# Message rows turned by pairs of f32 products that add in PSUM, in place of an addition on Pool and a transpose

## The chip, the core and the metric

The kernel runs on one NeuronCore of a Trainium2 chip. The metric is the device time of one execution in microseconds (us). Three runs of the kernel before gave 8523.1, 8536.45 and 8539.18 us; the median is 8536.45 us.

The engines are named as in the profile: PE is TensorE, DVE is VectorE, ACT is ScalarE, POOL is GpSimd, and SP is SyncE, which only issues transfers here. PEld is TensorE's loading of weights, which overlaps its matmuls.

## The reference

Two layers of a graph network run on 6250 nodes (160 values each) and 200000 edges sorted by destination. Layer 0, which the change touches, is an attention layer. For each edge it starts with a message, the sum of a row of one node table and a row of another:

```python
msg_s = (s_n @ Ws_src)[src] + (s_n @ Ws_dst)[dst]
msg_v = einsum('ncx,cd->ndx', v_n, Wv_src)[src] + einsum('ncx,cd->ndx', v_n, Wv_dst)[dst]
w1 = rbf @ W_rbf
m1_s, m1_v = cg_tp(msg_s, msg_v, y0, y1, w1[...], ...)
```

The message (64 scalars and 32 vectors of three) is multiplied by weights that depend on the edge (`cg_tp`, a tensor product), goes through further products to logits and values, and the values are summed over each destination node with softmax weights. Layer 1 is a second pass over the same edges and isn't touched. All of it is computed in f32.

## The kernel before

The two projected node tables (`src_tab`, `dst_tab`) lie in HBM, 160 values a row. The edges are handled in 391 groups of 512, a group being four tiles of 128 edges. Every engine has its own program, written out by hand: a `step` for each group, run by `schedule` (the first two groups and the last ones written out, a loop over pairs of groups between them). Semaphores alone order the engines against each other. Buffers come in pairs, chosen by `slot`, the parity of the group.

What a group goes through, with the lines that the profile names:

- **Pool** copies the group's indices (L721), gathers four tiles of source rows and four of destination rows by indirect DMAs (L727), adds the two into `msg` (L737), and multiplies the edge features by the edge's geometry into `edge` (L744, two inputs in SBUF). In step g it adds group g+2, takes the indices of group g+4, gathers two tiles of that, forms the edge product of group g+2, and gathers the other two tiles.
- **TensorE**, in step g: first pair of edge products (L774); sum of the products of group g-2 (L809); second pair of edge products (L774); projection of the sums (L818); spreading of the logits (L798); message products (L785, most of them); turning of the softmax weights (L803); the last of the message products (L785); and the turning of group g+1's message rows (L780): four tiles, columns 0 to 127 into one PSUM bank and columns 32 to 159 into another, eight transposes of 128 x 128.
- **ScalarE** copies the turned rows out of PSUM into `turned_low` and `turned_high` (L903) and, behind that in its queue, widens the logits (L918). It also does the nonlinear functions.
- **VectorE** multiplies edge products by turned rows into `blocks` (L1037, two with `turned_low` and two with `turned_high`), which the message products read. Further on in a group it raises the running maxima, forms the second tensor product, and ends with `gated` (L1141, two inputs in SBUF), just ahead of the next group's `blocks`.
- **SyncE** loads edge features, geometry and destination rows for the coming groups; its load of features for group g+4 waits for the edge product of group g+2.

Twelve further windows, for groups whose edges reach many destination nodes, go through L798, L803, L809 and L818 again, near the end of the loop.

Of the kernel before, what the change touches and what calls it, by code (L numbers as in the profile page):

```python
# [16 lines left out]
ALU = mybir.AluOpType  # L17
# [3 lines left out]
P = 128  # L21
N_NODES, N_EDGES = 6250, 200000
CS, CV, NB, HEADS, AS, AV = 64, 32, 16, 4, 16, 8
D = CS + 3 * CV
TILES = 4
# [487 lines left out]


def group_of(ap, g):

    return ap[g] if isinstance(g, int) else ap[bass.ds(g, 1)].squeeze(0)

def layer0(nc, ctx, A, K):
# [3 lines left out]
    s = {n: ctx.enter_context(nc.semaphore("l0_" + n)) for n in (  # L523
        "edge0", "edge1", "edge_y0", "edge_y1", "dst0", "dst1", "got0", "got1", "indexed", "summed", "scaled",
        "turned", "turned_copied", "weighed", "block_done", "message", "message_s", "tanh", "scalars", "leaky", "vector",
# [5 lines left out]
    with ExitStack() as sx:  # L531
        def tmp(name, shape, dt=F32):
            return sx.enter_context(nc.sbuf_tensor(name, shape, dt))
# [81 lines left out]
        got_dst = [tmp(f"got_dst{i}", [P, TILES, D]) for i in range(2)]  # L615
        msg = [tmp(f"msg{i}", [P, TILES, D]) for i in range(2)]
        edge = [tmp(f"edge{i}", [P, GE]) for i in range(2)]
# [57 lines left out]
        with nc.Block() as block:  # L675
# [38 lines left out]
            @block.gpsimd  # L714
            def _(pool):
                def wait(sm, value):

                    wait_apart(pool, sm, value, s["tick"])

                def take_idx(g, slot):  # L720
                    pool.tensor_copy(idx[slot][:], idx_all[:, bass.ds(g, 1), :].rearrange("p a c -> p (a c)")).then_inc(s["indexed"], 1)  # L721
                    wait(s["indexed"], g + 1)

                def gather(slot, tiles):
                    for t in tiles:
                        for buf, table, c in ((got_src, src_tab, t), (got_dst, dst_tab, TILES + t)):
                            pool.indirect_dma_start(  # L727
                                out=buf[slot][:, t, :], out_offset=None, in_=table[:, :],
                                in_offset=bass.IndirectOffsetOnAxis(ap=idx[slot][:, c:c + 1], axis=0)
                            ).then_inc(s[f"got{slot}"], 16)  # L730

                def add_message(g, slot, use, first):
                    wait(s[f"got{slot}"], use * 128 + 128)
                    if not first:
                        wait(s["turned"], g * 2 - 2)
                        wait(s["weighed"], g * 4 - 5)
                    pool.tensor_tensor(msg[slot][:], got_src[slot][:], got_dst[slot][:], ALU.add).then_inc(s["summed"], 1)  # L737

                def scale_edge(g, slot, use, first):
                    wait(s[f"edge{slot}"], use * 48 + 48)  # L740
                    if not first:
                        wait(s["weighed"], g * 4 - 4)
                        wait(s["message"], g - 1)
                    pool.tensor_tensor(edge[slot][:], rbf8[slot][:], y8[slot][:], ALU.mult).then_inc(s["scaled"], 1)  # L744

                def step(g, slot, use, now, mid, late):
                    if isinstance(g, int) and g + 2 >= NG:
                        return
                    further = not (isinstance(g, int) and g + 4 >= NG)
                    add_message(g + 2, slot, use + 1, False)  # L750
                    if further:
                        take_idx(g + 4, slot)
                        wait(s["summed"], g + 3)
                        gather(slot, (0, 1))
                    scale_edge(g + 2, slot, use + 1, False)
                    if further:
                        gather(slot, (2, 3))

                for first in range(2):
                    take_idx(first, first)  # L760
                    gather(first, range(TILES))
                for first in range(2):
                    add_message(first, first, 0, True)
                    scale_edge(first, first, 0, True)
                    take_idx(first + 2, first)
                    wait(s["summed"], first + 1)
                    gather(first, range(TILES))
                schedule(step, 2)(pool)

            @block.tensor  # L770
            def _(pe):
# [5 lines left out]
                def turn_message(slot, half):  # L777
                    c = (slice(0, P), slice(32, D))[half]
                    for t in range(TILES):
                        last = nc.tensor.transpose(pT[:, 512 * half + P * t:512 * half + P * t + P], msg[slot][:, t, c], ident[:])  # L780
                    last.then_inc(s["turned"], 1)
# [40 lines left out]
                def step(g, slot, use, now, mid, late):  # L822
# [58 lines left out]
                    if now and not last_group(g):  # L881
                        pe.wait_ge(s["summed"], g + 2)
                        if mid:
# [6 lines left out]
                        turn_message(other, 1)  # L890
                pe.wait_ge(s["summed"], 1)
                turn_message(0, 0)
# [993 lines left out]
```

## Time and profile before

The profiled execution took 8513.05 us, its span from first to last instruction 8511.2 us.

| | value |
|---|---|
| median of three runs | 8536.45 us |
| profiled execution, span | 8513.05 us, 8511.2 us |
| TensorE busy over the span | 7397.5 us (87%) |
| TensorE weight loads | 5774.9 us (68%) |
| VectorE busy | 7051.6 us (83%) |
| ScalarE busy | 3333.9 us (39%) |
| Pool busy | 5783.2 us (68%) |
| mean granted TensorE clock | 0.906 |
| layer 0's edge loop, first and last turning of message rows | 320.7 and 5971.8 us |

Layer 0's edge loop fills about two thirds of the span. Shares over the whole span mix it with the node stages and with layer 1, so what the loop is worth is read from stretches inside it. In a timeline a row merges neighbouring instructions of one line on one engine: its first column is the start, its second the time from the start of the first to the end of the last. Ends of matmuls are modelled, so the distance from one row's start to the next row's start is the safer measure of a block on TensorE. In brackets stands how long the engine was idle ahead of the row, and what ended that ("issue" is time in which the engine waited for nothing that the profile shows).

### The profile page before, as it was taken

How to read it: one execution, taken by the hardware profiler on the slowest of the kernel's cores; microseconds unless marked ns; L12 is line 12 of the kernel's file. 1: busy time of each engine (PE TensorE's matmuls, PEld its weight loads, DVE VectorE, ACT ScalarE, POOL GpSimd, SP SyncE). 2: the span in 40 equal slices, each digit the busy share in tenths (PEclk: the TensorE clock that was granted, in tenths of full speed). 3: DMA queues.
4: the chain of work that ended last, by engine and by line, in shares of the span. 5: the costliest groups of instructions: out<-in, count | busy, mean ns of one | idle time of the engine just before them, and what ended most of it. 6: DMA issues, size and time to landing. Idle time of an engine off the chain costs nothing. (4 is left out here: it accounts for less than half of the span.)

```text
span 8511.2 us, 227004 instructions
## 1 busy us (share of the span) xinstructions
PE 7397.5 (87%) x64208; PEld 5774.9 (68%) x64209; DVE 7051.6 (83%) x17670; ACT 3333.9 (39%) x8767; POOL 5783.2 (68%) x5894
## 2 busy tenths in 40 slices
PE   2599999999999999999999999878867777777777
PEld 1488888788888888888888888766644444444445
DVE  4699999999999999999999999766448888888884
ACT  1244444444444444444444444333223333333333
POOL 0477777777777777777777777654007777777772
PEclk8799999999999999999999999988657777777788
DMA  4344444444444444444444444322003333333331
GB/s 53 78 101 103 102 101 101 102 101 102 101 102 102 102 101 103 102 101 101 103 101 102 101 102 102 85 66 58 9 17 74 73 74 73 74 73 73 73 74 43
DMA packets 616629, 725.62 MB, mean 85 GB/s; under 512 B 284133, under 2 KB 390885, under 8 KB 616574
## 3 DMA queue, kind: packets, MB, share of 16 engines
q0 software_dynamic: 225408, 385.00, 20.5%
q1 hardware_dynamic: 391165, 339.92, 15.5%
q8 instruction: 30, 0.49, 0.0%
q14 instruction: 26, 0.21, 0.0%
HBM read 708.40 MB, written 16.06 MB: 85 GB/s over the span
## 5 line engine op out<-in xcount | busy, mean ns | idle before, releaser
L785 PE MATMUL bank_pair<-w_msg,blocks 128*128 128x160 f32 (+2 forms) x15640 | 2080.5, 288 | 85.5 <-DVE blocks L1037 48.7
L785 PEld LDWEIGHTS bank_pair<-w_msg,blocks 128*128 128x128 f32 x15640 | 1974.6, 192 | 177.3 <-DVE blocks L1037 176.9
L727 POOL DMA_INDIRECT got_src<-src_tab,idx x1564 | 1609.8, 1029 | 659.3 <-POOL idx L721 358.5
L1518 POOL DMA_INDIRECT gotf<-f_tab,idx x1568 | 1512.3, 964 | 517.1 <-issue 372.0
L727 POOL DMA_INDIRECT got_dst<-dst_tab,idx x1564 | 1491.2, 953 | 529.1 <-issue 479.7
L809 PEld LDWEIGHTS bank_pair<-weights_t,product 128*128 128x128 f32 x12896 | 1497.2, 195 | 309.8 <-issue 295.5
L809 PE MATMUL bank_pair<-weights_t,product 128*128 128x128 f32 x12896 | 1574.0, 281 | 9.4 <-ACT weights_t L939 8.2
L774 PE MATMUL bank_pair<-edge,w_edge 64*128 64x512 f32 x3128 | 884.8, 642 | 10.1 <-DVE blocks L1037 10.1
L1548 PE MATMUL bank_pair<-w_fc,hid 64*128 64x192 f32 x3136 | 443.5, 409 | 453.2 <-DVE val L1685 444.4
L1554 PE MATMUL bank_pair<-val,to_node 128*64 128x193 f32 x6272 | 831.5, 424 | 2.9 <-DVE total L1692 1.7
L946 ACT ACTIVATE rl<-bank_pair 128x256 f32<-128x256 f32 x391 | 150.2, 384 | 1738.7 <-PE bank_pair L785 1738.7
L1554 PEld LDWEIGHTS bank_pair<-val,to_node 128*64 128x64 f32 x6272 | 529.7, 174 | 314.4 <-issue 198.7
L1548 PEld LDWEIGHTS bank_pair<-w_fc,hid 64*128 64x128 f32 x3136 | 307.9, 225 | 631.3 <-issue 331.8
L1624 ACT ACTIVATE val<-pre,y_edge 128x160 f32<-128x160 f32 x1568 | 543.1, 417 | 468.2 <-DVE pre L1667 428.3
L907 ACT ACTIVATE product<-gated,y_edge 128x96 f32<-128x96 f32 x1564 | 458.0, 363 | 526.9 <-DVE gated L1141 526.7
L744 POOL TENSOR_TENSOR edge<-rbf,y 128x512 f32<-128x512 f32 x391 | 501.7, 1283 | 198.6 <-PE bank_pair L785 191.2
L737 POOL TENSOR_TENSOR msg<-got_src,got_dst 128x640 f32<-128x640 f32 x391 | 606.7, 1552 | 14.2 <-PE bank_pair L774 7.1
L1005 DVE SCALAR_TENSOR_TENSOR sums<-sums,factors,win_scaled 128x41 f32 x806 | 454.8, 603 | 92.9 <-DVE win_scaled L998 92.6
L1037 DVE TENSOR_TENSOR blocks<-bank_pair,turned_low 128x512 f32<-128x512 f32 x782 | 500.8, 680 | 32.8 <-PE bank_pair L774 28.2
L1037 DVE TENSOR_TENSOR blocks<-bank_pair,turned_high 128x512 f32<-128x512 f32 x782 | 502.7, 684 | 24.7 <-PE bank_pair L774 20.3
L1060 DVE TENSOR_TENSOR product<-gated,y_edge 128x1024 f32<-128x1024 f32 x391 | 476.2, 1218 | 0.0
L780 PE MATMUL bank_pair<-ident,msg 128*128 128x128 f32 x3128 | 406.3, 273 | 51.0 <-POOL msg L737 51.0
(286 smaller groups left out, 11871.6 us busy)
## 6 DMA issues: line engine op xcount, KB each, us to landing
rbf<-in_rbf SPq DMA_DIRECT2D x391, 256.0 KB
dst_bc<-in_dst_rows SPq DMA_DIRECT2D x391, 256.0 KB
y<-in_y SPq DMA_DIRECT2D x391, 128.0 KB
y<-in_y SPq DMA_DIRECT2D x391, 96.0 KB
gotf<-f_tab,idx POOLq DMA_INDIRECT x1568
got_src<-src_tab,idx POOLq DMA_INDIRECT x1564
got_dst<-dst_tab,idx POOLq DMA_INDIRECT x1564
rbf<-in_rbf SPq DMA_DIRECT2D x392, 32.0 KB
```

The lines of the kernel that those rows point to most:

```text
L727: pool.indirect_dma_start(out=buf[slot][:, t, :], out_offset=None, in_=table[:, :], in_offset=bass.IndirectOffsetOnAxis(ap=idx[slot][:, c: ...
L737: pool.tensor_tensor(msg[slot][:], got_src[slot][:], got_dst[slot][:], ALU.add).then_inc(s["summed"], 1)
L744: pool.tensor_tensor(edge[slot][:], rbf8[slot][:], y8[slot][:], ALU.mult).then_inc(s["scaled"], 1)
L774: nc.tensor.matmul(ebank[half], w_edge[r, pair, :], weigh.operand[r, :], start=True, stop=True).then_inc(s["weighed"], 1)
L785: return nc.tensor.matmul(to, blocks[rows, k, P * t:P * t + P], w_msg[rows, c0:c1], start=start, stop=stop)
L809: last = nc.tensor.matmul(sum_bank[:, P * b:P * b + P], product[slot][:, t, b, :], weights_t[:, t, :], start=t == 0, stop=t == TILES - 1)
L1037: dve.tensor_tensor(blocks[:, k, :], ebank[k % 2], (turned_low, turned_high)[k // 2][:], ALU.mult).then_inc(s["block_done"], 1)
L1060: dve.tensor_tensor(to[:, :, :, 0:CS], gated[:, :, 0:CS].unsqueeze(2).broadcast_to(by_s), y[:, :, 0:4].unsqueeze(3).broadcast_to(by_s), AL ...
L1518: pool.indirect_dma_start(out=got[k][:, t, :], out_offset=None, in_=f_tab[:, :], in_offset=bass.IndirectOffsetOnAxis(ap=idx[k][:, t:t + 1] ...
L1548: last = nc.tensor.matmul(weights[k % 2][:, t, 0:192], hid[k % 2][r, P * (t % 2):P * (t % 2) + P], K["w_fc2"][r, :], start=True, stop=True)
L1554: last = nc.tensor.matmul(win[half][WIN * side:WIN * side + WIN, :], nodes, val[k][:, t, HALF1 * side:HALF1 * side + HALF1], start=start, ...
L1624: last = nc.scalar.activation(val[k][:, t, 0:D], pre[:, t, 0:D], ACT.Copy, scale=y_edge[k][:, t, 0:1])
```

## The change

The addition on Pool, its semaphore `summed` and the two buffers `msg` are gone. TensorE multiplies the gathered source rows by the identity into a PSUM tile, and then the destination rows by the identity into the same tile, where they add up. Pool's step now waits for group g+1's gathers to land, copies the indices of group g+3 and forms group g+2's edge product; then it waits until group g+1's rows have been turned (both halves), and gathers all four tiles of group g+3 into the buffers that this frees. TensorE's turning waits for the gathers themselves.

```diff
-        msg = [tmp(f"msg{i}", [P, TILES, D]) for i in range(2)]
...
                 def step(g, slot, use, now, mid, late):
-                    if isinstance(g, int) and g + 2 >= NG:
-                        return
-                    further = not (isinstance(g, int) and g + 4 >= NG)
-                    add_message(g + 2, slot, use + 1, False)
+                    other = 1 - slot
+                    further = not (isinstance(g, int) and g + 3 >= NG)
                     if further:
-                        take_idx(g + 4, slot)
-                        wait(s["summed"], g + 3)
-                        gather(slot, (0, 1))
-                    scale_edge(g + 2, slot, use + 1, False)
+                        wait(s[f"got{other}"], next_use(slot, use) * 128 + 128)
+                        take_idx(g + 3, other)
+                    if not (isinstance(g, int) and g + 2 >= NG):
+                        scale_edge(g + 2, slot, use + 1, False)
                     if further:
-                        gather(slot, (2, 3))
+                        wait(s["turned"], g * 2 + 4)
+                        wait(s["indexed"], g + 4)
+                        gather(other, range(TILES))
 
                 for first in range(2):
                     take_idx(first, first)
+                    wait(s["indexed"], first + 1)
                     gather(first, range(TILES))
                 for first in range(2):
-                    add_message(first, first, 0, True)
                     scale_edge(first, first, 0, True)
-                    take_idx(first + 2, first)
-                    wait(s["summed"], first + 1)
-                    gather(first, range(TILES))
+                wait(s["got0"], 128)
+                take_idx(2, 0)
+                wait(s["turned"], 2)
+                wait(s["indexed"], 3)
+                gather(0, range(TILES))
                 schedule(step, 2)(pool)
...
                 def turn_message(slot, half):
                     c = (slice(0, P), slice(32, D))[half]
                     for t in range(TILES):
-                        last = nc.tensor.transpose(pT[:, 512 * half + P * t:512 * half + P * t + P], msg[slot][:, t, c], ident[:])
+                        to = pT[:, 512 * half + P * t:512 * half + P * t + P]
+                        nc.tensor.matmul(to, got_src[slot][:, t, c], ident[:], start=True, stop=False)
+                        last = nc.tensor.matmul(to, got_dst[slot][:, t, c], ident[:], start=False, stop=True)
                     last.then_inc(s["turned"], 1)
...
                     if now and not last_group(g):
-                        pe.wait_ge(s["summed"], g + 2)
+                        pe.wait_ge(s[f"got{other}"], next_use(slot, use) * 128 + 128)
...
-                pe.wait_ge(s["summed"], 1)
+                pe.wait_ge(s["got0"], 128)
                 turn_message(0, 0)
```

`next_use(slot, use)` is the use count of the other slot's next group: `use` for slot 0, `use + 1` for slot 1.

## Rows read from the trace of the kernel before

**Rows 1.** Busy time by stage: length, PE, PEld, DVE, ACT, POOL, clock, DMA share, GB/s.

```profile
4000.00:5000.00 1000.00, 964.97 (x9175) 805.09 (x9174) 919.19 (x2365) 441.70 (x1072) 777.84 (x787) 1.00 0.42 102
```

**Rows 2.** Timeline of TensorE over one group: start, length, line, operation, count.

```profile
3004.87 1.04 PE L780 MATMUL bank_pair<-ident,msg 128*128 128x128 f32 x8
3005.84 1.13 PE L774 MATMUL bank_pair<-edge,w_edge 64*128 64x512 f32 x4
3006.90 3.84 PE L809 MATMUL bank_pair<-weights_t,product 128*128 128x128 f32 x32
3010.67 1.13 PE L774 MATMUL bank_pair<-edge,w_edge 64*128 64x512 f32 x4
3011.73 0.46 PE L818 MATMUL bank_pair<-w_val,held 128*32 128x41 f32 x32
3012.42 0.63 PE L798 MATMUL bank_pair<-ident,logits_wide 128*128 128x128 f32 x4 [0.23 <-issue]
3013.17 4.45 PE L785 MATMUL bank_pair<-w_msg,blocks 128*128 128x160 f32 x34
3017.53 0.65 PE L803 MATMUL bank_pair<-ident,weights 128*128 128x128 f32 x4
3018.02 0.83 PE L785 MATMUL bank_pair<-w_msg,blocks 128*128 128x128 f32 x6
3018.69 1.04 PE L780 MATMUL bank_pair<-ident,msg 128*128 128x128 f32 x8
```

**Rows 3.** Waits of TensorE, 1000 to 5000 us: total us, times, longest us.

```profile
PE bank_pair L785 <- DVE blocks L1037: 26.1, 41, 0.9
PE bank_pair L803 <- ACT weights L958: 9.3, 21, 0.5
PE bank_pair L774 <- DVE blocks L1037: 4.8, 20, 0.2
```

**Rows 4.** Timeline at the end of the loop, the last two turnings.

```profile
5957.38 1.04 PE L780 MATMUL bank_pair<-ident,msg 128*128 128x128 f32 x8
...
5971.15 1.04 PE L780 MATMUL bank_pair<-ident,msg 128*128 128x128 f32 x8
```

**Rows 5.** Costliest groups of the page: count, busy us, mean ns, idle before.

```profile
L785 PE MATMUL bank_pair<-w_msg,blocks 128*128 128x160 f32 (+2 forms) x15640 | 2080.5, 288 | 85.5 <-DVE blocks L1037 48.7
...
L809 PE MATMUL bank_pair<-weights_t,product 128*128 128x128 f32 x12896 | 1574.0, 281 | 9.4 <-ACT weights_t L939 8.2
...
L780 PE MATMUL bank_pair<-ident,msg 128*128 128x128 f32 x3128 | 406.3, 273 | 51.0 <-POOL msg L737 51.0
```

**Rows 6.** Timeline of ScalarE and VectorE in the group of rows 2.

```profile
3006.20 0.59 ACT L903 ACTIVATE turned_high<-bank_pair 128x512 f32<-128x512 f32 x1
...
3007.82 0.68 DVE L1141 TENSOR_TENSOR gated<-vec,gates 128x384 f32<-128x384 f32 x1
...
3008.43 1.27 DVE L1037 TENSOR_TENSOR blocks<-bank_pair,turned_low 128x512 f32<-128x512 f32 x2
...
3011.83 1.29 DVE L1037 TENSOR_TENSOR blocks<-bank_pair,turned_high 128x512 f32<-128x512 f32 x2
```

**Rows 7.** Timeline of Pool over one group, from addition to addition.

```profile
3013.16 1.55 POOL L737 TENSOR_TENSOR msg<-got_src,got_dst 128x640 f32<-128x640 f32 x1
...
3015.72 0.98 POOL L727 DMA_INDIRECT got_src<-src_tab,idx  x1 [0.89 <-POOL idx L721]
...
3027.01 1.56 POOL L737 TENSOR_TENSOR msg<-got_src,got_dst 128x640 f32<-128x640 f32 x1
```

**Rows 8.** Timelines of VectorE and Pool where the two run together.

```profile
5003.64 1.93 DVE L1141 TENSOR_TENSOR gated<-vec,gates 128x384 f32<-128x384 f32 x1
...
5003.86 1.28 POOL L744 TENSOR_TENSOR edge<-rbf,y 128x512 f32<-128x512 f32 x1
```

**Rows 9.** Timeline of TensorE at the start of the loop, groups 0 and 1.

```profile
320.67 1.97 PE L780 MATMUL bank_pair<-ident,msg 128*128 128x128 f32 x8 [50.95 <-POOL msg L737]
...
349.99 7.34 PE L785 MATMUL bank_pair<-w_msg,blocks 128*128 128x160 f32 x34 [7.29 <-DVE blocks L1037]
```

More of the change, by code:

```diff
@@ L512, in mid_use, with next_use @@
     return use if slot == 1 else use - 1
+def next_use(slot, use):
+    return use if slot == 0 else use + 1
 def group_of(ap, g):
@@ L523, in layer0 @@
     s = {n: ctx.enter_context(nc.semaphore("l0_" + n)) for n in (
-        "edge0", "edge1", "edge_y0", "edge_y1", "dst0", "dst1", "got0", "got1", "indexed", "summed", "scaled",
+        "edge0", "edge1", "edge_y0", "edge_y1", "dst0", "dst1", "got0", "got1", "indexed", "scaled",
         "turned", "turned_copied", "weighed", "block_done", "message", "message_s", "tanh", "scalars", "leaky", "vector",
@@ L721, in take_idx @@
                     pool.tensor_copy(idx[slot][:], idx_all[:, bass.ds(g, 1), :].rearrange("p a c -> p (a c)")).then_inc(s["indexed"], 1)
-                    wait(s["indexed"], g + 1)
                 def gather(slot, tiles):
@@ L730, in gather @@
                             ).then_inc(s[f"got{slot}"], 16)
[L732 to L737, printed above, removed]
                 def scale_edge(g, slot, use, first):
```

## The prediction

> **What bounds the kernel now.** I read the table by stage first, then the timeline of one steady group on TensorE, then the waits, and last the other engines in the same stretch. The table shows layer 0's edge loop at a granted clock of 1.00, the upper of the two levels (2.4 GHz), with TensorE busy 965 of 1000 us and VectorE 919 [rows 1]. A busy engine is not yet the bound, so the timeline decides. From one turning of message rows (L780, starting at 3004.87) to the next (3018.69) a group takes 13.82 us, and TensorE's rows stand end to end in it: the only gaps are 0.23 us before L798 and some tenths before the long L785 [rows 2]. The 9175 TensorE instructions of 1000 us, at 128 a group (8 + 40 + 32 + 32 + 4 + 4 + 8 by lines L774, L785, L809, L818, L798, L803, L780), are 71.7 groups, so a group takes 13.95 us on average. The waits fill that difference: from 1000 to 5000 us, 287 groups, TensorE's matmuls waited 26.1 + 9.3 + 4.8 = 40.2 us for VectorE and ScalarE, 0.14 us a group [rows 3].
>
> Pool deserves a second look, since its rows also fill the period: from one addition (3013.16) to the next (3027.01) it stands idle only in short gaps [rows 7]. Who paces whom is told by the end of the loop, where Pool has no gathers left: there too one turning follows the other after 13.77 us [rows 4]. So Pool merely fits into TensorE's period, and TensorE's own stream is the bound.
>
> **TensorE: 8 transposes become 16 products.** Eight transposes take one instruction each (L780: 3128 = 391 x 8), whereas an f32 product takes two: the source has 20 products a group at L785 and the profile 15640 = 391 x 40 instructions; L809 has 16 a group and 12896 = 403 x 32 (391 groups and 12 extra windows) [rows 5]. Sixteen products with 128x128 weights and 128 moving columns in f32 are therefore 32 instructions, exactly the shape and number of L809's block. That block runs from 3006.90 to the next line's start at 3010.67, 3.77 us; the eight transposes run from 3004.87 to 3005.84, 0.97 us [rows 2]. The change adds 3.77 - 0.97 = 2.80 us of TensorE a group, and 391 x 2.80 = 1095 us.
>
> The pitch of the new pairs is the unknown size. Below: the six 128-column instructions of L785 take 0.67 us (3018.02 to 3018.69), 0.112 each, so 32 take 3.57, an addition of 2.60 a group, 1017 us. Above: the 34 mixed instructions of L785 take 4.36 us (3013.17 to 3017.53), 0.128 each, so 4.10, an addition of 3.13, 1224 us [rows 2]. I take L809's, since form and count are the same; the weight loads beside it are of the same size as the new ones.
>
> Is it covered? The turning stands between the last message product of a group and the first edge product (L774) of the next on one in-order queue that has no gap of that size, so nothing covers it. What could give time back is a wait that ends elsewhere. The steady wait before the long L785 doesn't: VectorE's two block products with turned_high start at 3011.83, when L774's second call ends (3010.67 + 1.13 = 11.80), and L785 starts when they end [rows 2, 6]. Both ends of that chain move with TensorE.
>
> **VectorE and ScalarE get slack.** `gated` (L1141) doesn't depend on the turning and stays at 3007.82 to 3008.50. The first block products then wait for L774's first call, now at 5.84 + 2.80 to 9.77, so they start near 9.8 instead of 8.43; the work between them and the second pair (9.70 to 11.83, 2.13 us) ends near 13.2, and the second pair is released at 11.80 + 2.80 = 14.60 [rows 2, 6]. VectorE so gains about 1.3 us of slack at each of two places. ScalarE's copy of turned_high moves from 6.20 to about 8.7, still ahead of the blocks that read it; the widened logits queued behind it move to about 9.9 and are wanted by L798 at 12.42 + 2.80.
>
> **Pool's addition goes.** It took 1.55 us a group [rows 7] on an engine off the path, so its own time is worth nothing. But it has a side effect. `gated` took 1.93 us instead of 0.68 when Pool's two-input product (1.28 us) ran beside it, and the block products behind it came late by as much [rows 6, 8]. By this trace such stalls are what the 40.2 us of waits come from. (The Trainium skill, "SBUF — State Buffer", section "Who interferes with whom", says that a VectorE instruction with two SBUF inputs and a GpSimd one that reads SBUF exclude each other for the whole instruction; the 1.93 us agrees. By that rule alone every addition that goes could free up to 1.55 us of VectorE, which the sum doesn't use.) One of Pool's two such instructions goes and the other meets new slack. At most all waits vanish: 0.14 x 391 = 55 us; at least none. I take 50.
>
> **Pool's new order.** The gathers for group g+3 now wait until group g+1's rows have been turned. Queued behind that wait are the eight gathers, the next index copy and the next edge product. The eight gathers take about 10.0 us (3015.72 to 3027.01 less the 1.28 of the edge product between them [rows 7, 8]). They start as a turning ends and their rows are wanted by the turning two groups later: 2 x 16.6 - 3.77 = 29 us. Pool's round (10.0 + 1.3 + 0.2 and about 0.9 for the index copy to take effect) is 12.4 us in a period of 16.6. The edge product waits, as before, for the previous group's messages and is wanted a group and more later, and so is SyncE's load that waits for it. All of it costs nothing; uncovered it would cost the excess of Pool's round over the period, which is negative. TensorE's changed wait (for the gathers instead of the sum) has only that group's turning and what follows on TensorE behind it, and ends long before.
>
> **The start.** Group 0's turning took 1.97 us at the lower clock, four times the instructions add some 6; but TensorE no longer waits for the addition, nor group 1's edge product for eight gathers and another addition, and part of a wait of 7.29 us in group 1 can go [rows 9]. Between +6 and -25, I take -10.
>
> **Sum.** 1095 - 50 - 10 = 1035 us on the profiled execution's 8513.05 (span 8511.2): 9548. The median of the runs shown, 8536.45, is 23.4 higher, so the forecast for the median is 9571, rounded to 9570.
>
> **Rivals.**
> One instruction per product, as for a transpose: 8 x 0.12 = 0.97 us a group more, 379 us, less the 60: 8855. The counts of L785 and L809 speak against it; the identity as an operand is the only thing that differs. Chance 0.03.
> Four transposes' time per product: 16 x 4 x 0.121 = 7.74 us, 6.77 more a group, 2647 us: 11,120 with the same 60 given back. L809's pitch (0.236 us a product, 1.95 transposes) speaks against it. Chance 0.02. (The Trainium skill, "TensorE: Matmul & The Clock Gate", section "Terms", calls the transpose mode 4 times faster for FP32; the trace's factor is 1.95 and decides.)
> Gathers that come late: if Pool's waits made turning, gathers and landing one series per group, the period would be 3.77 + 10.0 + landing; it decides from a landing of 2.8 us on. No row has the landing; at 5 us the period is 18.8, 2.2 more than forecast: about 10,430. The two buffers speak against it. Chance 0.05.
> Pool as pacemaker, the other side: were Pool's full period the bound, its lost 1.55 us would shorten every group by that, 391 x 1.55 = 606 us: 7930. It decides only if TensorE had over 2.80 + 1.55 us of idle time a group; it has some 0.5 [rows 2], and the tail without gathers runs no faster [rows 4]. Chance 0.03.
>
> **How the numbers follow.** The forecast has 0.87. Its own ends: 8536 + 1017 - 55 - 25 = 9473, and 8536 + 1224 + 6 = 9766; the same-shaped block makes the inner part far likelier, and with nothing given back it is 9631. With 0.13 outside, the range 9480 to 9690 holds 8 in 10. A measurement of this kernel tells 0.2% (17 us) from no change. Slower by more than that: 0.87 + 0.03 + 0.02 + 0.05 = 0.97, lowered to 0.96; faster 0.03; within 0.2%: 0.01.
>
> **What would show it.** L780's group has 391 x 32 = 12512 instructions, each block about 3.8 us; the period is 16.5 to 16.7 us; TensorE's waits for VectorE's blocks are nearly gone, while VectorE waits for L774 before both pairs of blocks; Pool waits for L780 before its gathers in every group. Wrong would be: 16 instructions a group, a wait of TensorE for gathers, a period under 16.3, or a granted clock under 1.00 in the loop.

## The result

The changed kernel takes 9467.85 us (median of 8 runs, 9464.19 to 9469.11) and the kernel before 8537.81 us (8 runs, 8523.1 to 8544.87): 930 us more, a ratio of 1.1091 with a 95% interval of 1.1079 to 1.1103. The forecast was 9570 with a range from 9480. The direction and the place hold; the time lies 102 us under the forecast and 12 us under the range.

The profiled execution of the changed kernel took 9467.56 us (span 9465.8), 954.5 more than that of the kernel before.

Busy time by stage after, for [rows 1]; the columns are those of there:

```profile
4000.00:5000.00 1000.00, 978.41 (x9239) 849.81 (x9239) 774.89 (x2005) 373.78 (x910) 558.94 (x607) 1.00 0.32 86
```

TensorE's idle time fell from 35 to 22 us in 1000, VectorE's busy time from 919 to 775, Pool's from 778 to 559, and the clock stayed at 1.00 (2.4 GHz). TensorE ran 9239 instructions, at 152 a group 60.8 groups: 16.45 us a group.

TensorE over one group after, for [rows 2]:

```profile
3003.23 0.39 PE L779 MATMUL bank_pair<-ident,got_src 128*128 128x128 f32 x2
3003.46 0.39 PE L780 MATMUL bank_pair<-ident,got_dst 128*128 128x128 f32 x2
...
3006.58 0.39 PE L780 MATMUL bank_pair<-ident,got_dst 128*128 128x128 f32 x2
3006.90 1.13 PE L772 MATMUL bank_pair<-edge,w_edge 64*128 64x512 f32 x4
3007.96 3.84 PE L809 MATMUL bank_pair<-weights_t,product 128*128 128x128 f32 x32
3011.73 1.13 PE L772 MATMUL bank_pair<-edge,w_edge 64*128 64x512 f32 x4
...
3014.23 4.45 PE L785 MATMUL bank_pair<-w_msg,blocks 128*128 128x160 f32 x34
3018.54 0.66 PE L803 MATMUL bank_pair<-ident,weights 128*128 128x128 f32 x4
...
3019.70 0.39 PE L779 MATMUL bank_pair<-ident,got_src 128*128 128x128 f32 x2
```

Sixteen pairs of instructions stand where eight single ones stood, two for each product. The block runs from 3003.23 to 3006.90, 3.67 us against 0.97, so it adds 2.70. The period is 16.47 us against 13.82, just under the 16.5 that the prediction gave as its lower sign. The long L785 takes 4.31 us to L803's start, against 4.36.

Waits from 1000 to 5000 us after, the only one of TensorE's matmuls first, for [rows 3] (total us, times, longest us):

```profile
PE bank_pair L798 <- issue: 56.0, 243, 0.2
...
POOL got_src L730 <- PE bank_pair L780: 734.5, 242, 3.1
...
DVE blocks L1037 <- PE bank_pair L772: 549.6, 477, 1.5
```

The 40.2 us in which TensorE's matmuls waited for VectorE and ScalarE are gone. VectorE now waits for TensorE ahead of its block products, and Pool waits for the turning before its gathers.

### The profile page after: what moved, and what is told of

Same layout as the page of the kernel before. It is cut to its first block and busy times, and to the rows that moved or that the text cites. A ratio compares the mean times of both kernels' runs of the same rounds, so it can differ in the third digit from the quotient of the medians.

```text
span 9465.8 us, 244411 instructions
## 1 busy us (share of the span) xinstructions
PE 8429.0 (89%) x73592; PEld 6845.8 (72%) x73593; DVE 7018.0 (74%) x17670; ACT 3326.2 (35%) x8767; POOL 5123.5 (54%) x5503
## 3 DMA queue, kind: packets, MB, share of 16 engines
q0 software_dynamic: 225408, 385.00, 16.5%
## 5 line engine op out<-in xcount | busy, mean ns | idle before, releaser
L730 POOL DMA_INDIRECT got_src<-src_tab,idx x1564 | 1527.5, 977 | 1535.7 <-PE bank_pair L780 1175.7
L785 PE MATMUL bank_pair<-w_msg,blocks 128*128 128x160 f32 (+2 forms) x15640 | 2069.7, 288 | 49.4 <-DVE blocks L1037 3.0
L785 PEld LDWEIGHTS bank_pair<-w_msg,blocks 128*128 128x128 f32 x15640 | 1963.4, 191 | 141.3 <-DVE blocks L1037 141.3
L809 PEld LDWEIGHTS bank_pair<-weights_t,product 128*128 128x128 f32 x12896 | 1499.1, 195 | 309.3 <-issue 294.9
L809 PE MATMUL bank_pair<-weights_t,product 128*128 128x128 f32 x12896 | 1575.9, 281 | 8.9 <-ACT weights_t L939 8.2
L779 PE MATMUL bank_pair<-ident,got_src 128*128 128x128 f32 x6256 | 1210.7, 275 | 41.6 <-DMA got_dst<-dst_tab,idx 41.6
L780 PE MATMUL bank_pair<-ident,got_dst 128*128 128x128 f32 x6256 | 1210.5, 275 | 0.0
L779 PEld LDWEIGHTS bank_pair<-ident,got_src 128*128 128x128 f32 x6256 | 951.0, 192 | 42.1 <-DMA got_dst<-dst_tab,idx 42.1
L780 PEld LDWEIGHTS bank_pair<-ident,got_dst 128*128 128x128 f32 x6256 | 950.8, 192 | 0.0
L912 ACT ACTIVATE held<-bank_pair 128x512 f32<-128x512 f32 x403 | 240.6, 597 | 1110.6 <-PE bank_pair L809 1108.0
```

Of the source, the lines that this page charges most:

```text
L730: pool.indirect_dma_start(out=buf[slot][:, t, :], out_offset=None, in_=table[:, :], in_offset=bass.IndirectOffsetOnAxis(ap=idx[slot][:, c: ...
L779: nc.tensor.matmul(to, got_src[slot][:, t, c], ident[:], start=True, stop=False)
L780: last = nc.tensor.matmul(to, got_dst[slot][:, t, c], ident[:], start=False, stop=True)
L785: return nc.tensor.matmul(to, blocks[rows, k, P * t:P * t + P], w_msg[rows, c0:c1], start=start, stop=stop)
L809: last = nc.tensor.matmul(sum_bank[:, P * b:P * b + P], product[slot][:, t, b, :], weights_t[:, t, :], start=t == 0, stop=t == TILES - 1)
```

## The experiments

Two questions were open. Why did the block cost 2.70 us and not 2.80? And where did the time come from that the change gives back, 391 x 2.70 - 954.5 = 101 us between the two profiles where 60 were forecast? Theory A: Pool's addition held VectorE up, and it is gone. Theory B: VectorE got slack beside the longer block on TensorE. After the first four runs theory C named the partner: an instruction of VectorE with two inputs in SBUF is held up by any two-input instruction of Pool, and it costs time only where VectorE has no slack; rival D had the gathers' work on Pool hold it up. Each time below is a median, with its ratio to the kernel before, run beside it on the same chip, and the 95% interval. What an edit gives or takes is read from these medians, since that of the kernel before differs from one experiment to the next (8521 to 8558).

**Source rows alone, by transposes.** The changed order with TensorE's old work.

```diff
-                        nc.tensor.matmul(to, got_src[slot][:, t, c], ident[:], start=True, stop=False)
-                        last = nc.tensor.matmul(to, got_dst[slot][:, t, c], ident[:], start=False, stop=True)
+                        last = nc.tensor.transpose(to, got_src[slot][:, t, c], ident[:])
```

> The order of the changed kernel with TensorE's old work: eight transposes a group, of the gathered source rows alone (the destination rows are gathered but left out of the message). Common to both theories: TensorE's 2.70 us a group (the products' block, 3.67 us, less the transposes' 0.97) go, so the period falls by 2.7 us from 16.47. Theory A (the time given back comes from Pool's addition, whose two-input reads held VectorE up): with the addition gone the waits of before don't return, 13.75 to 13.8 us a group, 8440 to 8480 us. Theory B (it comes from the 2.7 us of slack that VectorE got beside the longer TensorE block): with the slack gone Pool's edge product stalls VectorE on the path again, 13.9 us or more a group, 8520 us or more.

8512.43 us, ratio 0.995 (0.9933 to 0.9966). The waits of TensorE from 1000 to 5000 us (total us, times, longest us) show it waiting for VectorE's blocks, and more than before, although the addition is gone:

```profile
PE bank_pair L784 <- DVE blocks L1036: 90.7, 160, 0.6
PE bank_pair L797 <- issue: 68.1, 286, 0.3
```

Its period over the loop, from the starts of 285 turnings, is 14.02 us, so theory A's 13.75 to 13.8 and its 8440 to 8480 fall. The time is 8 us under theory B's band too, and 46 us under the kernel before beside it (8558.09): dropping the addition, together with the new order on Pool, gives 0.5% (0.3 to 0.7%).

**Addition kept, two products a tile.** The kernel before with TensorE's new work.

```diff
-                        last = nc.tensor.transpose(pT[:, 512 * half + P * t:512 * half + P * t + P], msg[slot][:, t, c], ident[:])
+                        to = pT[:, 512 * half + P * t:512 * half + P * t + P]
+                        nc.tensor.matmul(to, msg[slot][:, t, c], ident[:], start=True, stop=True)
+                        last = nc.tensor.matmul(to, msg[slot][:, t, c], ident[:], start=True, stop=True)
```

> The kernel before, Pool's addition and order kept, each tile of the summed rows turned by two full products with the identity, the second overwriting the first with the same values: 32 instructions a group as in the changed kernel. Theory A (addition): its stalls stay on the path, 8537 + 391 x 2.70 = 9590 us, 16.65 us a group. Theory B (slack): the stalls stay in VectorE's rows but TensorE no longer waits for them: 16.45 us a group and 9470 to 9530 us, as the changed kernel.

9479.96 us, ratio 1.1077 (1.1058 to 1.1095), the time that theory B gave. The first row below is from the waits of TensorE, the second from VectorE's groups by line (count, busy us, mean ns, idle before): TensorE's matmuls wait for no other engine, while `gated` on VectorE takes 1105 ns in the mean instead of some 557.

```profile
PE bank_pair L800 <- issue: 55.6, 242, 0.2
```

```profile
L1143 DVE TENSOR_TENSOR gated<-vec,gates 128x384 f32<-128x384 f32 x243 | 268.6, 1105 | 8.4
```

This stall, which comes from Pool's edge product, costs nothing, since TensorE's first edge products, for which VectorE waits next, are late by more. But it isn't the whole of what was there before: VectorE's sums, which took 631 ns in the mean beside Pool's addition (L1005), take 259 here. The longer block gives Pool room too. In the kernel before, Pool was idle for 5.2 us in all ahead of 287 additions; now it waits ahead of them for TensorE's second edge products (274.0 us in 232 waits), and so the addition runs beside VectorE's block products, which have one input in SBUF:

```profile
3007.95 1.29 DVE L1039 TENSOR_TENSOR blocks<-bank_pair,turned_high 128x512 f32<-128x512 f32 x2 [1.47 <-PE bank_pair L774]
3008.09 1.54 POOL L737 TENSOR_TENSOR msg<-got_src,got_dst 128x640 f32<-128x640 f32 x1 [1.20 <-PE bank_pair L774]
```

So the longer block takes the cost away in two ways: one collision of the two engines is covered by VectorE's slack, the other doesn't happen any more. Theory B named the first only.

**One product a tile.** The same with the second product left out, 16 instructions a group.

```diff
-                        nc.tensor.matmul(to, msg[slot][:, t, c], ident[:], start=True, stop=True)
                         last = nc.tensor.matmul(to, msg[slot][:, t, c], ident[:], start=True, stop=True)
```

> The kernel before with one product with the identity in place of each transpose: 16 instructions a group in place of 8. The block should take 16 x 0.112 + 0.10 = 1.89 us, 0.9 more than the transposes. Theory A: 391 x 0.9 = 352 us, 8890. Theory B: the 0.9 us of slack already takes up most of the stalls, which last up to 1.4 us: 8820 to 8860.

8810.19 us, ratio 1.0296 (1.0279 to 1.0313): 252 us over the kernel before beside it, 10 us under theory B's band. The block took 1.88 us and the period 14.69 us (from 3002.48 to 3017.17 in its timeline), so the step from 8 to 16 instructions is 0.91 us, 356 us by 391, and some 100 of them are given back at once. From this run to the one before it the block grows by 3.67 - 1.88 = 1.79 us, 700 by 391, and the time by 670: the first 0.9 us of slack takes most of what there is to take.

**An addition that nobody reads.** The changed kernel with the addition put back on Pool, just ahead of the index copy.

```diff
+                        pool.tensor_tensor(msg[other][:], got_src[other][:], got_dst[other][:], ALU.add).then_inc(s["summed"], 1)
                         take_idx(g + 3, other)
```

> The changed kernel with the addition put back on Pool, into buffers that nobody reads, just ahead of the index copy: TensorE's work is unchanged. Theory A: the addition holds VectorE up again, and it falls into the chain of running maxima that the weights wait for, where there is no slack: 9500 to 9550 us. Theory B: 9460 to 9475, since VectorE has slack.

9555.67 us, ratio 1.116 (1.1125 to 1.1196), with runs from 9518.79 to 9584.28, a little over theory A's band. Timelines of VectorE and Pool at two places where the addition falls, the second with TensorE's row behind it:

```profile
3003.39 2.06 DVE L994 TENSOR_TENSOR small<-small 128x1 f32<-128x1 f32 x1
...
3003.87 1.55 POOL L748 TENSOR_TENSOR msg<-got_src,got_dst 128x640 f32<-128x640 f32 x1
```

```profile
1035.02 2.18 DVE L992 TENSOR_TENSOR small<-small 128x1 f32<-128x1 f32 x1
...
1035.62 1.55 POOL L748 TENSOR_TENSOR msg<-got_src,got_dst 128x640 f32<-128x640 f32 x1
...
1038.19 0.66 PE L806 MATMUL bank_pair<-ident,weights 128*128 128x128 f32 x4 [1.61 <-ACT weights L961]
```

An instruction on 128 x 1 values that takes some 0.15 us alone took over 2. Which one it is decides the cost. L994 and L995 stand behind the step of the running maxima that releases the weights (L993): from 1000 to 5000 us they were held in 122 and 72 of 240 groups, and TensorE didn't wait. L992 stands ahead of it: it was held in 28 groups, and in just these TensorE waited for the weights, 45.2 us in 28 waits. So the addition does cost, but only where it falls on a step that TensorE waits for.

**The changed kernel again,** unedited, beside the next three.

> The changed kernel on the same chip as the next three, to stand beside the kernel with the addition kept: if VectorE's slack alone gives the time back, both stand within 0.3% of each other against the kernel before, near 1.108.

9465.57 us, ratio 1.106 (1.104 to 1.108), beside 1.1077 for the kernel with the addition kept. The two loops take the same 16.47 us a group.

**Transposes that add up.**

```diff
-                        nc.tensor.matmul(to, got_src[slot][:, t, c], ident[:], start=True, stop=False)
-                        last = nc.tensor.matmul(to, got_dst[slot][:, t, c], ident[:], start=False, stop=True)
+                        nc.tensor.matmul(to, got_src[slot][:, t, c], ident[:], start=True, stop=False, is_transpose=True)
+                        last = nc.tensor.matmul(to, got_dst[slot][:, t, c], ident[:], start=False, stop=True, is_transpose=True)
```

> The changed kernel with transposes in place of its products, the source rows' and the destination rows' meant to add up in PSUM: 16 instructions a group in place of 32. Expected by the pitch of 0.112: a block of 16 x 0.112 + 0.09 = 1.88 us, 1.79 less than the changed kernel's, so 391 x 1.79 = 700 us less: 8770. Rival: a transpose that adds takes as long as a product: 9467. A second question that the run answers is whether such transposes add up or overwrite, which doesn't touch the time.

8762.74 us, ratio 1.0238 (1.022 to 1.0257), 703 us under the changed kernel where 700 were expected, and the transposes do add up. TensorE's timeline:

```profile
3000.81 0.27 PE L779 MATMUL bank_pair<-ident,got_src 128*128 128x128 f32 x1
3000.92 0.27 PE L780 MATMUL bank_pair<-ident,got_dst 128*128 128x128 f32 x1
...
3002.65 1.13 PE L772 MATMUL bank_pair<-edge,w_edge 64*128 64x512 f32 x4
```

One instruction each, 0.11 us apart, 1.84 us for the block. So addition in PSUM costs 206 us over the kernel before when it is done in transpose mode, and 909 in the changed kernel's way (both on one chip).

**Addition by the transfers.**

```diff
-                            for buf, table, c in ((got_src, src_tab, t), (got_dst, dst_tab, TILES + t)):
+                            out=got_src[slot][:, t, :], out_offset=None, in_=table[:, :],
+                            in_offset=bass.IndirectOffsetOnAxis(ap=idx[slot][:, c:c + 1], axis=0),
+                            compute_op=ALU.bypass if first == 0 else ALU.add
...
+                        gather(other, src_tab, 0)
...
+                        wait(s[f"got{other}"], next_use(slot, use) * 128 + 192)
+                        gather(other, dst_tab, TILES)
```

> The addition done by the transfers: the destination rows are gathered with an add into the buffer of the source rows, after these have landed, and eight transposes turn the sum. TensorE's work is that of the kernel before, Pool has no addition, and its edge product stands between the two kinds of gather. If the adding gathers cost Pool and the queue as much as plain ones, Pool's round is some 13.5 us and TensorE stays the bound: 8430 to 8520, at or under the kernel before. Rival: an adding gather costs Pool or the queue more (1.3 us a gather instead of 0.95 makes the round 15 us): 8900 or more.

9184.16 us, ratio 1.0737 (1.0718 to 1.0756): the rival. Pool's timeline, a plain gather, the edge product, and the first two that add:

```profile
3002.96 0.95 POOL L730 DMA_INDIRECT got_src<-src_tab,idx  x1 [0.30 <-issue]
3003.92 1.28 POOL L741 TENSOR_TENSOR edge<-rbf,y 128x512 f32<-128x512 f32 x1
3006.27 1.58 POOL L730 DMA_INDIRECT got_src<-dst_tab,idx  x1 [1.06 <-DMA got_src<-src_tab,idx]
3008.16 1.81 POOL L730 DMA_INDIRECT got_src<-dst_tab,idx  x1 [0.30 <-issue]
```

An adding gather holds Pool for 1.53 to 1.81 us in these rows and the ones that follow (1.64 in the mean) against 0.95, there is a wait for the source rows to land, and the round from edge product to edge product is 15.61 us (3003.92 to 3019.53). VectorE then waits for destination rows (393.7 us in 249 waits), whose load stands on SyncE behind a wait for Pool's edge product. TensorE, busy for 886 of the 1000 us from 4000 to 5000 us, had a granted clock of 0.97 there, under the 1.00 of before, which is part of the time.

**Pool only writes.** The run with source rows alone, and the edge product replaced as well.

```diff
-                    pool.tensor_tensor(edge[slot][:], rbf8[slot][:], y8[slot][:], ALU.mult).then_inc(s["scaled"], 1)
+                    pool.memset(edge[slot][:], 0.125).then_inc(s["scaled"], 1)
```

> As the run with transposes of the source rows alone, and Pool's edge product replaced by a fill of the same buffer with a constant, so that Pool has no instruction with two inputs left (destination rows and edge features are left out of the result). Theory C (VectorE's stalls come from Pool's two-input instructions): VectorE's stalls vanish, 13.77 us a group in every group, 9467 - 391 x 2.70 = 8411 us, up to 8430. Theory D (they come from the gathers' work on Pool, which is unchanged): the waits of the run with source rows alone stay, 8500 to 8530.

8422.91 us, 8421.84 to 8424.01, ratio 0.9841 (0.9824 to 0.9859): theory C, with all gathers still there, so D falls. The run with source rows alone (8512.43) differs from this one in Pool's edge product only. Beside the product VectorE's L1120 is held up, beside the fill it isn't (first row source rows alone, second this run):

```profile
L1120 DVE TENSOR_TENSOR lg<-lg,adot 128x256 f32<-128x256 f32 x285 | 271.0, 951 | 9.9
```

```profile
L1120 DVE TENSOR_TENSOR lg<-lg,adot 128x256 f32<-128x256 f32 x290 | 123.4, 426 | 10.1
```

What the addition did shows in VectorE's sums (L1005 before, L1004 here), first of the kernel before and then of this run. The last row is the only wait of TensorE's matmuls in this run:

```profile
L1005 DVE SCALAR_TENSOR_TENSOR sums<-sums,factors,win_scaled 128x41 f32 x574 | 339.9, 631 | 66.9 <-DVE win_scaled L998 66.9
```

```profile
L1004 DVE SCALAR_TENSOR_TENSOR sums<-sums,factors,win_scaled 128x41 f32 x582 | 127.0, 260 | 67.7 <-DVE win_scaled L997 67.7
```

```profile
PE bank_pair L797 <- issue: 67.4, 291, 0.3
```

The period is 13.77 us. The kernel before took 8556.39 beside it, so without the stalls that Pool's two instructions cause, and with the new order on Pool, the kernel is 133 us (1.6%) shorter; some 6 us of that are an earlier start of the loop (first turning at 314.2 instead of 320.7). The fill reads nothing and takes 0.53 us instead of 1.28, so this run doesn't tell two inputs from one.

**Pool's instructions timed.** The kernel before with the addition held until TensorE's second edge products and the edge product until `gated`, seven gathers between them, and the index copy moved ahead.

```diff
-                    add_message(g + 2, slot, use + 1, False)
+                    wait(s["weighed"], g * 4 + 4)
+                    wait(s["turned"], g * 2 + 2)
+                    add_message(slot)
...
+                        gather(slot, 0, 7)
+                    wait(s["gated"], g + 1)
+                    scale_edge(slot, use + 1)
...
+                        gather(slot, 7, 2 * TILES)
```

> The kernel before, with its addition and its transposes, and Pool's program moved: the index copy ahead of the addition, the addition held until TensorE's second pair of edge products is done (VectorE then works on block products, which have one input in SBUF), the edge product held until gated is done (block products again), and seven gathers between the two, one behind. Theory C (VectorE is held up where an instruction of its own with two inputs in SBUF meets one of Pool's two): both meet one-input instructions now, VectorE's stalls go, and the period is 13.77 us without any change to TensorE: 8420 to 8450. Rival: Pool's round, with these waits, gets longer than TensorE's (13.3 us by the rows, little room): 13.9 us or more a group, 8560 or more.

9090.55 us, ratio 1.0632 (1.0614 to 1.065), in the rival's range, at 15.5 us a group (258 in 4000 us). The edge product came late, because seven gathers took longer than the stretch that they were to fill, and met just the instructions that it should avoid. Timeline of VectorE and Pool:

```profile
2989.57 2.29 DVE L1050 TENSOR_TENSOR along<-gated,y_edge 128x384 f32<-128x384 f32 x1
2990.16 1.27 POOL L737 TENSOR_TENSOR edge<-rbf,y 128x512 f32<-128x512 f32 x1
```

2.29 us instead of 0.55, in the stretch between the two pairs of block products where TensorE waits for VectorE next. TensorE's long message products waited 303.8 us for the blocks from 1000 to 5000 us; its granted clock was 0.95 from 4000 to 5000 us, which is part of the time. It says nothing against theory C; the timing missed, and Pool's full round left no room for it.

**Only the index copy moved.** The edit is shown against the run just above.

```diff
-                    wait(s["weighed"], g * 4 + 4)
+                    wait(s["weighed"], g * 4 + 3)
...
-                        gather(slot, 0, 7)
-                    wait(s["gated"], g + 1)
+                        gather(slot, 0, 4)
+                    wait(s["message"], g + 1)
...
-                        gather(slot, 7, 2 * TILES)
+                        gather(slot, 4, 2 * TILES)
```

> As the run with Pool's two instructions timed, but with the waits and the split of the gathers as in the kernel before: only the index copy moves ahead of the addition, which shortens Pool's round by some 0.9 us. Theory C: the two instructions still meet two-input instructions of VectorE, more regularly now that Pool has time to wait, and the time stays within 1% of the kernel before, 8470 to 8620. Rival (Pool's full round was what held the kernel before): 8420 to 8450, as with the timed order.

8647.72 us, ratio 1.0109 (1.0092 to 1.0126), a little over the band. Pool's timeline shows that its round didn't get shorter:

```profile
3007.29 1.53 POOL L733 TENSOR_TENSOR msg<-got_src,got_dst 128x640 f32<-128x640 f32 x1
3009.61 0.98 POOL L727 DMA_INDIRECT got_src<-src_tab,idx  x1 [0.79 <-POOL msg L733]
...
3021.22 1.54 POOL L733 TENSOR_TENSOR msg<-got_src,got_dst 128x640 f32<-128x640 f32 x1
```

The first gather now waits 0.79 us for the addition, where it waited 0.89 for the index copy [rows 7], and the round is 13.93 us against 13.85. So the run doesn't test the rival, and whether Pool's full round is part of what holds the kernel before stays open. What it shows is that the collisions became more regular and cost more: TensorE waited 99.7 us in 166 waits for VectorE's blocks at L785's place, against 26.1 in 41.

**The edge product on VectorE.** The kernel before, the addition held until TensorE's second edge products, and VectorE forming the edge product ahead of its second pair of block products.

```diff
+                    if now and not last_group(g):
+                        scale_edge(other, use if slot == 0 else use + 1)
                     if now:
                         messages(g, 2)
```

> The kernel before with its addition and its transposes, the edge product moved from Pool to VectorE (just ahead of the block products with turned_high, a group ahead of its use), and Pool's addition held until TensorE's second pair of edge products is done, so that it runs beside VectorE's block products. Pool's round is then 12.6 us by the rows (1.55 + 0.8 + 10.05 + 0.2), under the period. Theory C: no two-input instruction of VectorE meets one of Pool's; VectorE pays about 0.68 us a group for the product, of which the 0.48 us that it waits at that place in the run where Pool only writes are free: 13.77 + 0.2 us a group, 8423 + 78 = 8500, between 8430 and 8520, under the kernel before. Rival: the addition runs over into VectorE's sums and maxima as in the run with an idle addition, or the product delays the blocks by its whole length: 8560 or more.

8481.65 us, ratio 0.9957 (0.994 to 0.9973) to 8521.22: faster than both kernels, if by 0.4%. The timeline has the addition beside the block products:

```profile
3007.35 1.27 DVE L1029 TENSOR_TENSOR blocks<-bank_pair,turned_high 128x512 f32<-128x512 f32 x2
3007.53 1.54 POOL L732 TENSOR_TENSOR msg<-got_src,got_dst 128x640 f32<-128x640 f32 x1
```

Neither is longer than alone. The sums behind them still meet the addition's end at times (338 ns in the mean against 260), and TensorE waits 46.3 us in 144 waits for the first blocks.

## Why the prediction missed

**What held.** TensorE's stream is the bound, each f32 product takes two instructions where a transpose takes one, nothing covers the added block, the clock stays, the gathers come in time behind their new wait, and the steady wait before the long L785 is what it was. Four rivals fell in the profile: 32 instructions a group, a pitch of two transposes a product, no wait for gathers in the loop, and no gain of 1.55 us a group from Pool's lighter round.

**The block, 2.80 a group: 2.70, 39 us in all.** The first step that failed was taking L809's block from start to start as the price of 32 such instructions. Weight loads of the kernel before (start, length, in brackets the loader's idle time ahead) show what is in it:

```profile
3004.76 0.91 PEld L780 LDWEIGHTS bank_pair<-ident,msg 128*128 128x128 f32 x8
...
3006.90 1.19 PEld L809 LDWEIGHTS bank_pair<-weights_t,product 128*128 128x128 f32 x10 [0.76 <-issue]
```

The turning's first weights are loaded 0.11 us ahead of its first matmul [rows 2]; L809's are loaded at its matmul's own start, 3006.90, after an idle time of the loader. The first of L809's 32 matmuls takes 377 ns and the others 275. So about 0.1 us of L809's block is an uncovered first load that the turning doesn't have. The products' pitch after is 0.223 us, 0.112 an instruction, the figure that the prediction kept as its lower end.

**What is given back, 60 forecast: 101 between the profiles, 41 us.** The second step that failed is the size of "at most all waits vanish: 55". It took the steady period as 13.82 and counted TensorE's listed waits. The floor was 13.77, which stands in [rows 4] and was read there as no faster, and the run in which Pool only writes has it throughout; from 13.955 (286 turnings) that is 0.18 us a group and not 0.14, 72 us for 391 groups and not 55. By stretches of the same groups, counted by turnings, 53 us came back in groups 48 to 334, 23 in the first 48, 17 in the last 56, and the loop starts 7 us earlier; the start gave more than its 10, and the last groups more than the steady ones. Part of the difference lies in the long L785, 0.05 us shorter to L803's start: VectorE's first step of the running maxima (L987) took 256 ns in the mean before (half of them 209 or more) and 159 after. In the runs with source rows alone and with Pool only writing it takes 160, and the same block 4.31 us again. That this is what shortens it was not tried by itself.

**Why it is given back.** The prediction gave both reasons, the addition that goes and the slack. The runs separate them in part. The longer block alone does it (addition kept, 16.47 us a group, no wait of TensorE for another engine), by slack on VectorE and on Pool; the addition's going, with the new order on Pool, gives 46 us of some 133 and leaves 14.02 us a group.

The trace of before shows why room on Pool counts, which the prediction, with Pool off the path, left out. TensorE's 40.2 us of waits aren't spread over the 287 groups. About every 195 us one of Pool's gathers starts late, and 37.6 of the 40.2 us stand within 40 us behind such a gather. One of them, the instructions of VectorE that Pool's addition and edge product then hold up (they take 0.21 and 0.68 us in the group of rows 2), and two waits of TensorE behind them:

```profile
4009.16 0.97 POOL L727 DMA_INDIRECT got_dst<-dst_tab,idx  x1 [2.19 <-issue]
4019.30 1.15 DVE L987 TENSOR_TENSOR small<-peak,side_far 128x1 f32 x1
4022.07 0.66 PE L803 MATMUL bank_pair<-ident,weights 128*128 128x128 f32 x4 [0.44 <-ACT weights L958]
4026.15 1.92 DVE L1141 TENSOR_TENSOR gated<-vec,gates 128x384 f32<-128x384 f32 x1
4032.62 4.45 PE L785 MATMUL bank_pair<-w_msg,blocks 128*128 128x160 f32 x34 [0.91 <-DVE blocks L1037]
```

Pool's round in the kernel before had no waiting time that could take up the 2.2 us, so the addition (at 4018.87) and the edge product (at 4026.36) fell later in VectorE's stream than in the groups between, which took 13.81 us. In the run where Pool only writes, such late gathers come too, 193 us apart, and no group is longer for it; after the change Pool waits some 3 us a group for the turning (734.5 us in 242 waits). No run took this delay away by itself, and what makes a gather late none shows.

In the changed kernel a collision is still there in every group, with the edge product: VectorE's L1121 takes 1323 ns in the mean against 477 before, and nobody waits for it. Its row by line in the changed kernel:

```profile
L1121 DVE TENSOR_TENSOR lg<-lg,adot 128x256 f32<-128x256 f32 x243 | 321.6, 1323 | 8.4
```

(The Trainium skill, "SBUF — State Buffer", section "Who interferes with whom", has two-input instructions of VectorE contend with GpSimd instructions that read SBUF and not with those that only write; the run with the fill, 8422.91 us, agrees, and so do the 128 x 1 instructions of 2.06 and 2.18 us beside an addition.)

**The median, 23 us.** The third step that failed: the forecast carried the distance from profile to median, 23.4 us, over to the changed kernel. That has none: 9467.85 against 9467.56. The kernel before stands 24.8 above its profile, and its medians beside the experiments lie between 8521 and 8558. The runs without stalls on the path are steady (a spread of 5 us after, of 2 us where Pool only writes). That the distance is the stalls' own variation, as Pool's unlocked program shifts against VectorE's, fits this; no run shows it.

Together: 39 + 41 + 23 = 103 us, counted from the 9571 ahead of the rounding. Each of the three alone is more than the 12 us by which the time lies under the range.

## What to carry to other kernels

Price a block of matmuls by its pitch inside, and look at the weight loads for what its first instruction adds; a turning in f32 belongs in transpose mode, where it takes one instruction and not two. A stall between VectorE and Pool costs only where the engine that bounds the loop waits for it next, so ask where the slack lies before an instruction is moved, ask too whether the other engine has any idle time to take up a delay of its own, and take the floor of a loop from a stretch without stalls. A kernel whose engines run unlocked has its own spread; what lies between its profile and its median doesn't carry over.

## What the runs showed of the hardware

- Transposes in f32 with accumulation add up in PSUM, at 0.11 us for 128 columns, the pitch of a plain transpose (8762.74 us for the kernel).
- An adding indirect gather of 128 rows holds Pool for 1.53 to 1.81 us in nearly all cases (1.64 in the mean), a plain one for 0.95.
- VectorE instructions on 128 x 1 values took 2.06 and 2.18 us, longer than the addition of 1.55 us on Pool that ran beside them, against some 0.15 alone. Without Pool's two two-input instructions, and with the new order, the kernel is 133 us shorter.
- A gather on Pool started 2.2 us late about every 195 us, and most of TensorE's waits in the kernel before stand right behind these.
